# Re-ordering the queues of a two-layer residual kernel: fetches, branches, blocks, evictions and tiles

## What was changed

It does five things, in the order of the title's list. (1) GpSimd fetches four batches of chunk 2 as well and issues its first four fetches before it fills q; SyncE no longer waits for the ids ahead of a scale load, which ScalarE's queue issues. The clearing of the pad of x1 goes to GpSimd's start. Chunk 1's high part goes from ScalarE to GpSimd, chunk 2's from GpSimd to ScalarE. (2) The branch over further steps stands ahead of the picks of its block. (3) The order of layer 0's steps changes. (4) ScalarE's stream is re-ordered to match. (5) In VectorE's adapter loop the rows of adapter 1 are split ahead of the diagonal 6 and the low part 5, and those of adapter 4 ahead of the low part 6.

```diff
-POOL_SLOTS = ((0, 12, 16), (1, 0, 8))
-POOL_CHUNKS = (2, 3)
-ACT_CHUNKS = (0, 1)
+POOL_SLOTS = ((0, 12, 16), (1, 0, 8), (2, 0, 4))
+POOL_CHUNKS = (1, 3)
+ACT_CHUNKS = (0, 2)
-L0_ORDER = (("all", 0, 0), ("all", 0, 1), ("all", 1, 0), ("all", 1, 1), ("all", 0, 2), ("all", 1, 2), ("all", 2, 0),
-            ("all", 2, 1), ("all", 2, 2), ("all", 0, 3), ("all", 1, 3), ("all", 2, 3), ("all", 3, 0), ("all", 3, 1),
-            ("all", 3, 2), ("all", 3, 3))
+L0_ORDER = (("all", 0, 0), ("all", 0, 1), ("high", 0, 2), ("all", 1, 0), ("all", 1, 1), ("low", 0, 2), ("all", 1, 2),
+            ("all", 0, 3), ("all", 2, 0), ("all", 2, 1), ("all", 1, 3), ("all", 2, 2), ("all", 3, 0), ("all", 3, 1),
+            ("all", 3, 2), ("all", 2, 3), ("all", 3, 3))
-EYE_AFTER = {0: 6, 3: 7, **{a: a + 4 for a in range(4, NA - 4)}}
-LOW_AFTER = {0: 5, 3: 6, 6: 7, **{a: a + 1 for a in range(7, NA - 1)}}
+EYE_AFTER = {1: 6, 3: 7, **{a: a + 4 for a in range(4, NA - 4)}}
+LOW_AFTER = {1: 5, 4: 6, 6: 7, **{a: a + 1 for a in range(7, NA - 1)}}
...
 (SyncE)
-            sp.wait_ge(ids_row_in, 16)
-            load_scale(sp, 1, 1, 2)
             sp.wait_ge(order_ready, 1)
             gather_all(sp, 0, 0, POOL_SLOTS[0][1])
             gather_all(sp, 1, POOL_SLOTS[1][2], CB)
-            for c in (2, 3):
-                gather_all(sp, c, 0, CB)
+            gather_all(sp, 2, POOL_SLOTS[2][2], CB)
+            gather_all(sp, 3, 0, CB)
...
 (GpSimd)
+            g.memset(x1[:, :, B * S:], 0.0)
...
+            pool.wait_ge(order_ready, 1)
+            gather_all(pool, *POOL_SLOTS[0])
             pool.wait_ge(base_ready, 1)
             first_q(0)
-            gather_all(pool, *POOL_SLOTS[0])
+            gather_all(pool, *POOL_SLOTS[1])
...
             delta_one(0)
-            gather_all(pool, *POOL_SLOTS[1])
+            gather_all(pool, *POOL_SLOTS[2])
+            load_scale(pool, 2, 2, K)
             first_q(1)
             delta_one(1)
             x_low(0)
-            load_scale(pool, 2, 2, K)
+            x_low(1)
             first_q(2)
+            first_q(3)
             delta_one(2)
-            x_low(1)
-            first_q(3)
-            delta_one(3)
             x_low(2)
-            g.memset(x1[:, :, B * S:], 0.0)
             x_low(3)
             for a in range(FIRST):
                 eye(a)
+            delta_one(3)
...
 (ScalarE: load_scale(act, 1, 1, 2) behind load_w0; then, after masks_of(0, 2, KEEP))
+            x_high(0)
             delta_out(1)
             scales_out(1, 1, 2)
-            x_high(0)
             delta_out(2)
             w0_high(0)
-            x_high(1)
             masks_of(1, 0, KEEP)
+            x1_out(0, 0)
+            scales_out(2, 2, K)
+            x_high(2)
 (row_i, then)
-            x1_out(0, 0)
-            scales_out(2, 2, K)
-            delta_out(3)
             w0_high(1)
             x1_out(0, 1)
             masks_of(2, 0, KEEP)
+            delta_out(3)
...
 (the evictions follow the order of layer 0; w_high(2) stands ahead of x1_out(3, 0), w_high(4) behind
  x1_out(3, 2); rows_done(2) behind x1_out(3, 0), one more row behind x1_out(2, 3), the rest at the end)
...
 (VectorE: the sum of unused entries stands inside normalise(0); the branch ahead of the picks)
             for n, (m, begin, end) in enumerate(PIECES):
+                further_steps(n)
                 pick(n, 0, 1)
                 if m == 1 and begin == 0:
                     lists()
                 pick(n, 1, KEEP)
-                further_steps(n)
                 finish(n)
...
-            for a in range(FIRST - 1):
+            for a in range(FIRST):
                 w_low(a)
-            eye(FIRST)
-            w_low(FIRST - 1)
             split_rows(1, slice(0, 1), slice(0, TOK))
...
-            for a in range(FIRST + 1, MADE):
+            for a in range(FIRST, MADE):
                 eye(a)
...
 (TensorE: delta_of(2) and delta_of(3) stand ahead of the wait for past and at_pos)
```

## What the kernel has to compute

```python
# x (64, 32, 512) f32, codebook (64,), ids (64,) in 0..15, weight (512, 512), scale_log (512, 4, 1),
# lora_A (64, 512), lora_B (512, 64), W (16, 512, 512)
delta = lora_B @ lora_A * 0.5
cb = codebook / max(abs(codebook))
normalized = (weight + delta).reshape(512, 4, 128) / exp(scale_log)
idx = searchsorted((cb[:-1] + cb[1:]) * 0.5, normalized, side='left')   # thresholds aren't sorted
w = (cb[idx] - normalized) + normalized
w_eff = (w * exp(scale_log)).reshape(512, 512) + delta
x = x + x @ w_eff.T                                    # layer 0
x = x + einsum('bsi,boi->bso', x, W[ids])              # layer 1: one of 16 weights per batch
```

## Where the time went without the edit

| what | value |
|---|---|
| runs | 153.15, 154.42, 155.64 us; median 154.42 |
| profiled execution | 154.12 us, of which the span is 152.5 us |
| busy: TensorE / VectorE / ScalarE / GpSimd | 126.7 / 115.2 / 89.0 / 79.9 us |
| mean granted TensorE clock | 0.955 |
| DMA | 27.72 MB, mean 182 GB/s |

### Profiler output for the unedited kernel

How to read it: one execution, slowest core, us unless ns; L and a number is a source line. 1 busy time by engine, 2 the same in 40 slices (tenths; PEclk the granted TensorE clock), 3 DMA queues, 4 the chain that set the end, 5 groups by cost and what they waited for, 6 DMA issues and landing times.

```text
span 152.5 us, 2861 instructions
## 1 busy us (share of the span) xinstructions
PE 126.7 (83%) x530; PEld 102.6 (67%) x531; DVE 115.2 (76%) x164; ACT 89.0 (58%) x147; POOL 79.9 (52%) x81
## 2 busy tenths in 40 slices
PE   0185869735999999999974499999999999999990
PEld 0184857514777777777753378888888888888870
DVE  0777985989999995920999559569889989999900
ACT  2259959966916937716875403179935449494211
POOL 6717999989869930000000205654473768645520
PEclk9999999985799999999999559999999999999999
DMA  0877663844299800005995616989984730130123
GB/s 9 209 262 236 182 189 104 223 126 120 79 326 426 363 0 0 4 0 155 365 353 228 241 52 200 355 260 412 339 372 154 321 118 31 42 138 24 69 103 86
DMA packets 13341, 27.72 MB, mean 182 GB/s; under 512 B 2544, under 2 KB 9200, under 8 KB 11280
## 3 DMA queue, kind: packets, MB, share of 16 engines
q10 hardware_dynamic: 2160, 13.70, 24.8%
q1 hardware_dynamic: 8960, 8.77, 17.9%
q0 software_dynamic: 2208, 5.12, 10.0%
HBM read 23.38 MB, written 6.03 MB: 193 GB/s over the span
## 4 chain that ended last, share of the span: by engine, by line
PE 63%; DVE 10%; issue 10%; DMA 5%; ACT 4%; POOL 3%; DVEq 1%; POOLq 1%; SPq 0%; ACTq 0%
PE ps L1018 41%; PE ps L963 16%; PE ps_w L963 6%; DVE pairs L292 3%; DVE q L807 3%; DMA ids_row<-ids 3%; DMA raw<-x_t 2%; POOL raw L302 2%; ACT x L569 2%; ACT pairs L598 1%; DVE raw L288 1%; POOLq L295 1%; DVE tile_parts L889 1%; DVE tile_parts L887 1%; DVE ps_n L842 0%
## 5 line engine op out<-in xcount | busy, mean ns | idle before, releaser
L1018 PE MATMUL ps<-pairs,tile_parts 128*128 x276 | 65.7, 401 | 4.9 <-DVE tile_parts L889 4.0
L1018 PEld LDWEIGHTS ps<-pairs,tile_parts 128*128 128x128 f32 x276 | 53.6, 195 | 17.1 <-issue 5.8
L509 POOL DMA_INDIRECT result<-w_sb,row_now x21 | 34.0, 1621 | 56.3 <-issue 33.1
L963 PE MATMUL ps<-pairs,tile_parts 128*128 128x512 f32 x144 | 38.6, 428 | 7.1 <-ACT tile_parts L579 2.9
L292 DVE TENSOR_TENSOR pairs<-raw,pairs 128x2048 fp32r<-128x2048 f32 x16 | 36.6, 2285 | 7.8 <-ACT pairs L598 7.8
L963 PEld LDWEIGHTS ps<-pairs,tile_parts 128*128 128x128 f32 x144 | 29.3, 206 | 15.7 <-issue 5.3
L604 ACT ACTIVATE w_sb<-ps x23 | 13.8, 599 | 33.7 <-PE ps L1018 31.3
L598 ACT ACTIVATE pairs<-raw 128x2048 fp32r<-128x2048 f32 x16 | 30.7, 1917 | 1.4 <-DVE raw L288 0.7
L807 DVE COPY_PREDICATED q<-x,ps_v 128x512 f32<-128x512 uint16 x32 | 23.7, 740 | 3.7 <-ACT x L569 2.8
L889 DVE TENSOR_TENSOR tile_parts<-x,tile_parts (+1 forms) x23 | 16.0, 696 | 3.4 <-DVE tile_parts L887 2.5
L292 POOL TENSOR_TENSOR pairs<-raw,pairs 128x2048 fp32r<-128x2048 f32 x4 | 18.3, 4568 | 0.2
(11 more groups left out here) (138 smaller groups left out, 93.4 us busy)
## 6 DMA issues: line engine op xcount, KB each, us to landing
raw<-w_t ACTq DMA_DIRECT2D x12, 1024.0 KB, 5.4
raw<-w_t SPq DMA_DIRECT2D x4, 1024.0 KB, 7.5
raw<-x_t SPq DMA_DIRECT2D x52, 64.0 KB, 2.1
w_sb<-w ACTq DMA_DIRECT2D x1, 768.0 KB, 4.5
raw<-x_t POOLq DMA_DIRECT2D x12, 64.0 KB, 2.5
raw<-scales SPq DMA_DIRECT2D x2, 256.0 KB, 4.8
raw<-scales POOLq DMA_DIRECT2D x1, 512.0 KB, 4.8
result<-w_sb SPq DMA_DIRECT2D x6, 64.0 KB
```

The costliest lines, as they stand in the source:

```text
L509: g.indirect_dma_start(rows, bass.IndirectOffsetOnAxis(row_now[:, h:h + 1], 0), y[:, h, :], None, bounds_check=B * S - 1, oob_is_err=False ...
L963: last = mm(bank(m, c), w[:, m, k * P:(k + 1) * P], cols[:, :, k, :], start=(first and i == 0 and k == 0), stop=(last_piece and i == 2 and ...
L1018: last = mm(ps_y[:, h, :], xs[:, h, k * P:(k + 1) * P], pairs[:, bass.ds(at + (low + k * D), D)], start=(n == 0 and k == 0), stop=(n == 2 ...
```

## A guess before measuring

TensorE was taken as the bound, with four waits to win, and VectorE as layer 1's bound after the change. Layer 0 wins nothing; the last matmul moves from 148.6 to 143.6, 5.0 us off: 149.4 us, range 146.3 to 152.4.

## Measured

New time over old: 0.960, so faster.

The changed kernel takes **147.8 us** (147.38 to 148.40, four runs) against 154.39: ratio 0.960, 95% interval 0.953 to 0.968. Its profiled execution took 147.38 us, span 145.5.

A forecast was written before the change was run, and what follows sets the result against it.

The forecast's parts named there:

- the stated range: Whole kernel: 146.3 to 152.4 us, taking in rival A and the middle of the longer GpSimd chain rival.
- the forecast's own range: Whole kernel: 148.2 to 150.9 us around the forecast of 149.4, given a chance of 0.50.
- rival A: TensorE before block 1: the clock doesn't fall, everything follows 2.3 us earlier, 147.1 us; chance 0.27.
- GpSimd's chain: GpSimd's work up to x_low(1), ending at 34.8 us, which ends TensorE's wait in (0,1); it ended at 32.06 before.
- The 0.72 of register loads: GpSimd's second group, eight fetches: 0.72 us of register loads not covered, besides 4.45 us, ending at 18.3.
- I take 2.3: TensorE from the restart: a clock fall costs 2.3 us, taken among cases of 2.6, 2.0 and 0.
- Layer 0 "wins nothing": End of layer 0 on TensorE: 77.85 us against 77.95, so no gain.
- Chunk 3: Lands 2.3 us before 43.26; GpSimd reaches it at 41.0, its 2.05 us wait goes, low part done at 47.5.
- The prediction's other case: Chunk 3 still lands at 43.26, its low part done at 49.7; only the faster-clock case would lose 1 us.
- The 50.6 us: Layer 0: the time at which step (0,3) needs chunk 3's low part.
- VectorE as the bound: Layer 1: tile 2 to 9 takes 22.2 us, tile 9 to 23 39.8; VectorE takes 2.3 us of the gain.
- rival T: Follow-up forecast, adapter loop alone: TensorE bounds layer 1, so its wait and slow stretch count, 6 us, 148.3; no chance given.

The follow-up runs named there:

- the changed kernel's second profile: Profiled execution of a rerun of the changed kernel with no edit, one in which the clock fell; the rerun measured 148.05 us, 0.960.
- the two filled kernels: Overwritten matmuls added in TensorE waits: 16 on the kernel before, 152.52 us; 8 in (0,1) on the changed kernel with low part 4 late and diagonals 4-6 on GpSimd, 145.93.
- the filled kernel: Changed kernel with low parts 4 and 5 later, diagonals 4 to 6 on GpSimd, and 8 overwritten matmuls in TensorE's wait in (0,1): 145.93 us, 0.949.

## Looking back

### Why the prediction was right, and where it was off

The measured time lies in the stated range, but neither in the forecast's own range nor at rival A. The last matmul was forecast to end at 143.6 us and ended at 141.5 in the profiled execution. Four terms make up the difference: GpSimd's chain 1.1 earlier, the clock 2.3 less, layer 0's steps 0.3 more and layer 1 1.0 more. So two errors one way were in part made up by two small ones the other way, and in that the number was helped by luck.

**GpSimd's chain.** Right that it ends TensorE's last wait, and nearly right in its price: restarts 2.0 and 2.7 us later gave 1.8 and 2.7 at the end. Its length was 1.1 us too long (34.8 against 33.74). 0.6 of that is the first fetch, which began at 9.51 and not at 10.12: the constants and the clearing ended at 8.44, not 8.79, and the idle time behind them was 1.07, not 1.33. The rest is fetches and small operations a little shorter than in the sum. The 0.72 of register loads was not saved: it lay under the q copy for the first four of the eight fetches and came back ahead of the second four (0.75 idle, ahead of 15.35).

**The clock.** This is the term that was mis-sized: "I take 2.3", a fall before block 1 at its old time as the likeliest case. It did not fall in the profiled execution, fell in half of the runs, and then cost 1.4 us, not 2.3. The loss of 0.5 per us of slow stretch held up; the length did not. The sum had the clock down from the restart to 40.1, the time at which it rose in the kernel before. In the changed kernel's second profile it fell at 33.8, with the restart, and rose at 37.2: 3.4 us in place of 5.3, and 1.55 us more for the 24 matmuls. That the idle waits bring the fall, and that filling them keeps the clock up, the two filled kernels show. How often it falls in a given kernel the rows of the kernel before could not tell; four of eight runs make A's 0.27 look low, and the measured 147.8 is nearer to its 147.1 than to 149.4. A fall is free where another engine's chain covers it, as the kernel with GpSimd 1.9 us later shows. The Trainium skill's statement in "TensorE: Matmul & The Clock Gate", section "What's actually happening", that the number of slow matmuls differs from run to run of one kernel, agrees with the eight runs of the changed kernel.

**Layer 0 "wins nothing"** follows from these two and was wrong: it won 3.2 us with the clock up (40.7 us from the restart to 74.5, measured 74.75, so the steps of 2.84 held), and 1.7 with the fall. The clauses beside it held: block 1's weights by 34.4 (34.35), the part of (0,2) filling no gap (nothing lost without it), the branch worth at most 0.3 us while GpSimd binds.

**Chunk 3.** GpSimd still waited 0.74 us for it, until 40.56; it came to it at 39.8 and not at 41.0. It landed 2.7 us before 43.26, against 2.3 in the sum. SyncE's fetches, start and length of the whole group, before and after:

```profile
8.02 33.03 SPq L302 DMA_DIRECT2D raw<-x_t  x52
```

```profile
8.36 30.62 SPq L303 DMA_DIRECT2D raw<-x_t  x48
```

The last of them was issued by 38.98 instead of 41.05, 2.1 us earlier. The Trainium skill ("DMA: Bandwidth & Descriptors", section "Issuing engines are not separate DMA queues") says that what is saved is the time to issue; the trace agrees, since the landing moved with the issue. The prediction's other case, a landing still at 43.26, doesn't follow from that statement. (The 50.6 us at which it has step (0,3) need the low part comes out as 51.3 by its own terms; nothing in the sum rests on it.)

**VectorE as the bound.** Right: 22.5 against 22.2 us from tile 2 to tile 9, and 39.8 from there to tile 23. The adapter loop was worth 1.3 us alone and 2.2 in the changed kernel by the medians (2.6 to 3.3 against its runs with the clock up), where rival T had put some 6 on it. It is the bound up to tile 9 only: from 100.15 on TensorE runs 15 tiles in 41.37 us, with VectorE's last split done 3.5 us before the end, so the two end in a near tie (143.6 was forecast from VectorE with the fall; less the 3.1 us of layer 0 that is 140.5, measured 141.5).

**The earlier weights of layer 1.** Not all of layer 1's 3.9 us are the loop's. With the old loop in the changed kernel the stretch from layer 0's end to the last matmul was 144.46 - 74.86 = 69.6 us, 1.0 less than the 70.6 of the kernel before, both with a slow stretch of some 6.8 us. In the kernel before VectorE had idled 6.61 us ahead of low part 2, waiting for the weight's high part on ScalarE:

```profile
72.28 2.29 DVE L292 TENSOR_TENSOR pairs<-raw,pairs 128x2048 fp32r<-128x2048 f32 x1 [6.61 <-ACT pairs L598]
```

In the changed kernel even low part 3 starts at 66.16, since ScalarE's new order makes the high parts among the evictions and (3,0) comes earlier. No run takes back these parts of the change, the order of the later steps and ScalarE's order, by themselves; the 1.0 us is a difference of two traces.

### To carry to other kernels

Before pricing a wait, ask which engine has as much work behind it: a wait of 4 us of the busiest engine, with a slow stretch behind it, was worth 2.2 to 3.3 us and not 6, since the engine that feeds it had little slack. When two engines can release a third and one of them is made faster, the gain ends where the other's chain does; walk both from their start. And a wait that lets TensorE's clock fall has two prices, its length and the slow matmuls behind it; filling it with matmuls whose sums are overwritten took 1.7 and 1.6 us off two kernels' medians and made the second one's runs alike.

### Unexpected

The spread of the changed kernel's runs (147.27 to 149.46) is mostly two clusters by the granted clock. With the wait filled it is 145.73 to 146.34. A median over few runs of such a kernel says mostly how many of them fell.

A VectorE operation with two inputs in SBUF and a diagonal on GpSimd did not overlap: 0.69 us became 1.66 and 1.74 beside a diagonal that GpSimd had started first, and 1.66 and 1.54 in the filled kernel. The Trainium skill ("SBUF — State Buffer", section "Who interferes with whom") has VectorE and GpSimd share a pair of ports under an exclusive lock, and a VectorE instruction with two SBUF inputs contend with a GpSimd instruction that reads SBUF; the trace agrees. Moving work from VectorE to GpSimd saves VectorE's time only where VectorE isn't at such an operation.
